# Two expert layers with top-2 gates: dense products over all experts, or picked rows gathered into blocks by expert

### What is the reference?

```python
# first expert layer: 8 experts, top 2, hidden width 512
logits = xf @ Wr.T
topk_w, topk_i = jax.lax.top_k(logits, 2)
gates_k = jax.nn.softmax(topk_w, axis=-1)
gates = zeros((N, 8)).at[arange(N)[:, None], topk_i].add(gates_k)
for e in range(8):
    h = jax.nn.gelu(xf @ W1[e].T, approximate=False)
    out = out + gates[:, e:e + 1] * (h @ W2[e].T)
# second expert layer: 16 experts of hidden width 96, top 2, and a shared one
t = swiglu5(xf @ shared_w1 + shared_b1, ...)        # clips, sigmoid, two products
z = t @ shared_w2 + shared_b2
w, idx = jax.lax.top_k(softmax(xf @ gate_w + gate_b), 2)
w = w / w.sum(-1, keepdims=True)
cw = (one_hot(idx, 16) * w[..., None]).sum(1)
te = swiglu5(einsum('nd,edh->enh', xf, expert_w1) + expert_b1, ...)
y = einsum('ne,end->nd', cw, einsum('enh,ehd->end', te, expert_w2) + expert_b2)
return y + z
```

### What was edited?

The gate stage now keeps the two picks of each token as ones and ranks them: products with a triangle of ones and with ones count the earlier picks of each expert, for each half of the tokens. Each expert's list starts at a multiple of 256 slots, and the expert of each block is stored as an integer. GpSimd scatters the normed rows of the tokens to their two slots in DRAM with indirect DMAs, 64 in all. A fixed number of blocks of 256 slots (23 a half in the first layer, 31 in the second, enough for any picks) is then loaded, transposed, taken through its expert with weights addressed by a register, and stored; GpSimd gathers the two results of each token with 64 further indirect DMAs, ScalarE and VectorE weigh and sum them, and TensorE transposes the sum back. The shared expert runs as sixteen blocks ahead of the others. The lists are filled with zeros ahead of time, and the raw weights are loaded before the layer norm. The diff, cut to its core:

```diff
+def tiles_in_half(experts):
+    return (TOP * N // HALVES + experts * (SLOTS_IN_TILE - 1)) // SLOTS_IN_TILE
...
+            pe.wait_ge(S["masks"], at(5))
+            pe.matmul(bank[:, 3, 0:P], ga_ones, ga_tri, start=True, stop=True)
+            pe.wait_ge(S["both"], at(1))
+            for h in range(HALVES):
+                picked = ga_both[:, h * (HT + 1) * E:(h + 1) * (HT + 1) * E]
+                pe.matmul(bank[:, 1 + h, 0:(HT + 1) * E], ga_tri, picked, start=True, stop=False)
+                for t in range(HT):
+                    last = pe.matmul(bank[:, 1 + h, (t + 1) * E:(HT + 1) * E].rearrange("p (t e) -> p t e", e=E),
+                                     ga_ones, picked[:, t * E:(t + 1) * E].unsqueeze(1).broadcast_to([P, HT - t, E]),
+                                     start=False, stop=(t == HT - 1))
...
+                                 AX_X, ALU.add))
+            link(v.tensor_scalar(base, start, float(SLOTS_IN_TILE), None, ALU.mult))
...
+                link(v.tensor_tensor(key, one, w, ALU.mult))
+                link(v.tensor_reduce(ga_slot[:, k, :], key, AX_X, ALU.add))
+            link(v.tensor_copy(slot_i, ga_slot))
+            for h in range(HALVES):
+                link(v.tensor_tensor(ga_cmp[0:1, h * nt * E:(h + 1) * nt * E].rearrange("p (j e) -> p j e", e=E),
+                                     bank[0:1, 3, 0:nt].unsqueeze(2).broadcast_to([1, nt, E]),
...
+        def rows_filled(sp, h):
+            whole = rows_scr[h].rearrange("(p a) d -> p (a d)", p=P)
+            parts = whole.shape[1] // FILL
+            sp.dma_start(whole.rearrange("p (x f) -> p x f", x=parts),
+                         zeros.bitcast(F32).unsqueeze(1).broadcast_to([P, parts, FILL])).then_inc(s_filled, 16)
...
+        SPARSE_TILES = (HALVES * NT0, HALVES * NT1)
+        RING_IN, RING_OUT, RING_GOT = 6, 3, 4
+        SX, TOTAL, STEP = {}, {}, {}
...
+        def sparse_pool(pool, which):
+            total = SPARSE_TILES[which]
+            for t in range(NT_):
+                h = t // HT
+                for k in range(TOP):
+                    pool.indirect_dma_start(out=rows_scr[h], out_offset=row_index(k, t), in_=ln_n[:, t, :],
+                                            in_offset=None).then_inc(SX[f"placed{h}"], 16)
+            for t in range(NT_):
+                h, r = t // HT, t % RING_GOT
+                if t % HT == 0:
+                    for x in range(RING_OUT):
+                        reached(pool, which, f"stored{x}", ring((h + 1) * total // HALVES, x, RING_OUT))
+                reached(pool, which, "summed", t + 1 - RING_GOT)
+                for k in range(TOP):
+                    pool.indirect_dma_start(out=got_rows[:, r, k, :], out_offset=None, in_=made_scr[h][0:total // HALVES * SLOTS_IN_TILE, :],
+                                            in_offset=row_index(k, t)).then_inc(SX[f"got{r}"], 16)
...
+        def sparse_sp(sp, which):
+            total = SPARSE_TILES[which]
+            nt = total // HALVES
+            def tile_rows(scr, n):
+                j = n % nt
+                return scr[n // nt][j * SLOTS_IN_TILE:(j + 1) * SLOTS_IN_TILE, :].rearrange("(q p) d -> p q d", p=P)
+            def load(n):
+                if n % nt == 0:
+                    reached(sp, which, f"placed{n // nt}", TOP * HT)
+                reached(sp, which, "turned", n + 1 - RING_IN)
+                sp.dma_start(turn_rows[:, n % RING_IN, :, :], tile_rows(rows_scr, n)
+                             ).then_inc(SX[f"loaded{n % RING_IN}"], 16)
+            for n in range(RING_IN - 1):
+                load(n)
+            for n in range(total):
+                if n + RING_IN - 1 < total:
+                    load(n + RING_IN - 1)
+                reached(sp, which, "made", n + 1)
+                sp.dma_start(tile_rows(made_scr, n), made_rows[:, n % RING_OUT, :, :]
+                             ).then_inc(SX[f"stored{n % RING_OUT}"], 16)
...
+        def turn_in(pe, which, n, low):
+            reached(pe, which, f"loaded{n % RING_IN}", n // RING_IN + 1)
+            reached(pe, which, "low", low)
+            for q in range(2):
+                last = pe.transpose(turned_in(n)[:, q * P:(q + 1) * P],
+                                    turn_rows[:, n % RING_IN, q, :], ident[:, :])
+            last.then_inc(SX["turned"], 1)
...
+        def part_scaled(act, which, t):
+            reached(act, which, f"got{t % RING_GOT}", TOP * (t // RING_GOT + 1))
+            reached(act, which, "summed", t - 1)
+            act.activation(part_sum[:, t % 2, :], got_rows[:, t % RING_GOT, 0, :], ACT.Copy,
+                           scale=share[:, 0, t:t + 1]).then_inc(SX["part"], 1)
+        def summed(v, which, t):
+            reached(v, which, "part", t + 1)
+            reached(v, which, "back", t - 1)
+            v.scalar_tensor_tensor(out=both_sum[:, t % 2, :], in0=got_rows[:, t % RING_GOT, 1, :],
...
+        def expert_of(eng, n, top):
+            return eng.value_load(tile_expert[0:1, n:n + 1], min_val=0, max_val=top - 1)
...
+        def moe_pe(pe):
+            total = SPARSE_TILES[0]
+            def up(n):
+                reached(pe, 0, "low", n + 1)
+                reached(pe, 0, "copied", n + 1)
+                for g in range(2):
+                    reached(pe, 0, "act", 2 * (n - 2) + g + 1)
+                    for k in (2 * g, 2 * g + 1):
+                        out = bank[:, 1 + n % 2 * 2 + g, k % 2 * SLOTS_IN_TILE:(k % 2 + 1) * SLOTS_IN_TILE]
+                        high, low = (mo_w[:, n % 2, x, k * P:(k + 1) * P] for x in range(2))
+                        pe.matmul(out, high, mo_h(n, 0), start=True, stop=False)
+                        pe.matmul(out, high, mo_h(n, 1), start=False, stop=False)
+                        last = pe.matmul(out, low, mo_h(n, 0), start=False, stop=True)
+                    last.then_inc(SX["up"], 1)
+            def down(n):
+                e = expert_of(pe, n, E0)
+                reached(pe, 0, "act", 2 * n + 2)
+                reached(pe, 0, "made", n)
+                for q in range(2):
+                    for k in range(FB):
+                        last = pe.matmul(bank[:, 5, q * P:(q + 1) * P],
+                                         mo_r[:, n % 2, k, q * P:(q + 1) * P],
+                                         w_e2_flat[:, bass.ds(e * FF + k * P, P)], start=(k == 0), stop=(k == FB - 1))
+                last.then_inc(SX["down"], 1)
+            turn_in(pe, 0, 0, 0)
+            turn_in(pe, 0, 1, 0)
+            up(0)
+            for n in range(total):
+                if n + 2 < total:
+                    turn_in(pe, 0, n + 2, n + 1)
+                if n + 1 < total:
+                    up(n + 1)
+                down(n)
+                for t in moe_home(n - 1):
+                    turn_back(pe, 0, t)
...
+            for n in range(total):
+                for g in range(2):
+                    reached(act, 0, "up", 2 * n + g + 1)
+                    reached(act, 0, "down", n - 1)
+                    act.activation(mo_r[:, n % 2, 2 * g:2 * g + 2, :].rearrange("p k c -> p (k c)"),
+                                   bank[:, 1 + n % 2 * 2 + g, :], ACT.Gelu).then_inc(SX["act"], 1)
+                if n + 2 < total:
+                    high(n + 2)
+                for t in moe_home(n):
+                    part_scaled(act, 0, t)
...
+        def moe_dve(v):
+            total = SPARSE_TILES[0]
+            w = w_both(0)
+            def copy(n):
+                e = expert_of(v, n, E0)
+                reached(v, 0, "up", 2 * (n - 1))
+                v.tensor_copy(mo_w[:, n % 2, :, :], w[:, :, bass.ds(e * FF, FF)]).then_inc(SX["copied"], 1)
+            def low(n):
+                reached(v, 0, "high", n + 1)
+                v.tensor_tensor(mo_h(n, 1), turned_in(n), mo_h(n, 0), ALU.subtract).then_inc(SX["low"], 1)
...
+            for n in range(total):
+                if n + 2 < total:
+                    copy(n + 2)
+                    low(n + 2)
+                reached(v, 0, "down", n + 1)
+                reached(v, 0, f"stored{n % RING_OUT}", n // RING_OUT)
+                v.tensor_copy(made_rows[:, n % RING_OUT, :, :].rearrange("p q d -> p (q d)"),
+                              bank[:, 5, 0:SLOTS_IN_TILE]).then_inc(SX["made"], 1)
+                for t in moe_home(n):
+                    summed(v, 0, t)
...
+        def swi_pe(pe):
+            total = SHARED + SPARSE_TILES[1]
+            def up(n):
+                i = n - SHARED
+                reached(pe, 1, "low", n + 1)
+                if i >= 0:
+                    reached(pe, 1, "copied", i + 1)
+                passed(pe, "clip_u", n - 2)
+                for g in range(2):
+                    out = bank[0:I1, 1 + n % 3, g * SLOTS_IN_TILE:(g + 1) * SLOTS_IN_TILE]
+                    if i >= 0:
+                        high, low = (sw_w(i)[:, x, g, :] for x in range(2))
+                    else:
```

(217 more changed lines are left out.)

451 lines of the change are left out of this document (193 added, 258 removed).

### What does the profiler show before the change?

The page is one execution under the profiler, slowest core; times in us unless marked ns, Lnnn a source line. Parts: engine busy times, 40 slices in busy tenths (PEclk is TensorE's granted clock), DMA queues, the critical chain, the costliest instruction groups (busy, mean ns, idle before and its releaser), DMA issues.

```text
span 3118.6 us, 46499 instructions
## 1 busy us (share of the span) xinstructions
PE 2436.5 (78%) x11431; PEld 1289.3 (41%) x11431; DVE 2070.9 (66%) x3769; ACT 1281.6 (41%) x1990; POOL 1219.8 (39%) x1257
## 2 busy tenths in 40 slices
PE   2569786499677999999947999984699996367777
PEld 1356534377343233333215666642244442334444
DVE  3745447444545888888872222248699996889998
ACT  1334532245342455555522333332244444145555
POOL 5300102100203688888843000005355554445553
PEclk9779888699786899999967999997799998589999
DMA  3644303543106111111132112114222223233333
GB/s 79 225 119 117 97 7 126 186 118 88 60 0 239 29 41 43 47 37 47 30 111 59 43 42 43 42 43 162 70 56 56 56 56 93 70 78 74 72 71 75
DMA packets 245379, 242.33 MB, mean 78 GB/s; under 512 B 29975, under 2 KB 183881, under 8 KB 244877
## 3 DMA queue, kind: packets, MB, share of 16 engines
q1 hardware_dynamic: 244236, 238.86, 28.5%
q0 software_dynamic: 1024, 2.10, 0.5%
HBM read 147.98 MB, written 92.04 MB: 77 GB/s over the span
## 4 chain that ended last, share of the span: by engine, by line
PE 45%; DVE 22%; issue 13%; SPq 8%; DMA 4%; POOL 4%; ACT 2%; DVEq 1%; POOLq 0%; ACTq 0%; PEldq 0%
PE bank L1663 7%; PE bank L1140 5%; PE bank L1070 5%; PE bank L1134 5%; PE bank L1106 4%; SPq L929 4%; DVE work L1245 2%; PE bank L1606 2%; PE bank L1608 2%; PE bank L1607 2%; DVE work L1899 2%; DVE work L451 2%; PE bank L1433 2%; POOL work L643 2%; PE bank L1440 2%
## 5 line engine op out<-in xcount | busy, mean ns | idle before, releaser
L1198 ACT ACTIVATE work<-bank 128x1024 f32<-128x1024 f32 (+2 forms) x704 | 522.8, 743 | 664.7 <-PE bank L1106 344.8
L1245 DVE TENSOR_REDUCE work<-bank 128x1 f32<-128x512 f32 (+1 forms) x896 | 530.6, 627 | 81.3 <-PE bank L1070 60.2
L900 POOL TENSOR_TENSOR r_work<-work 128x1024 fp32r<-128x1024 f32 (+4 forms) x256 | 425.9, 1664 | 238.0 <-ACT work L1198 237.7
L1070 PE MATMUL bank<-work 96*128 96x512 bf16 (+1 forms) x896 | 335.1, 377 | 58.3 <-DMA work<-v_scr 47.0
L900 DVE TENSOR_TENSOR r_work<-work 128x1024 fp32r<-128x1024 f32 (+3 forms) x256 | 297.2, 1161 | 21.1 <-ACT work L1198 19.6
L1134 PE MATMUL bank<-work 128*64 128x512 bf16 (+1 forms) x896 | 276.8, 378 | 27.6 <-ACT work L1211 22.6
L1140 PE MATMUL bank<-r_work,vr_all 128*64 128x512 f32 (+1 forms) x896 | 297.2, 402 | 0.0
L1106 PE MATMUL bank<-work 99*128 99x512 bf16 (+1 forms) x896 | 269.5, 362 | 0.5 <-ACT work L1198 0.5
L1606 PE MATMUL bank<-r_work 128*128 128x512 f32 (+1 forms) x464 | 249.8, 538 | 14.4 <-DMA work<-in_sb 8.0
L1696 DVE TENSOR_TENSOR work<-bank,work 128x512 f32<-128x512 f32 x64 | 44.2, 691 | 313.1 <-PE bank L1663 313.1
L1687 ACT ACTIVATE work<-bank 128x512 f32<-128x512 f32 x256 | 153.0, 598 | 240.7 <-PE bank L1608 225.1
(11 more groups left out here) (215 smaller groups left out, 4320.5 us busy)
## 6 DMA issues: line engine op xcount, KB each, us to landing
z_scr<-work SPq DMA_DIRECT2D x384, 64.0 KB, 1.9
work<-z_scr SPq DMA_DIRECT2D x96, 256.0 KB, 3.9
work<-g_scr SPq DMA_DIRECT2D x64, 256.0 KB, 4.8
work<-k_stack SPq DMA_DIRECT2D x64, 222.0 KB
work<-q_stack SPq DMA_DIRECT2D x64, 216.0 KB
work<-q_stack SPq DMA_DIRECT2D x64, 192.0 KB
work<-k_stack SPq DMA_DIRECT2D x64, 192.0 KB
work<-g_scr SPq DMA_DIRECT2D x64, 192.0 KB, 5.9
```

The source lines that it names most:

```text
L900: eng.tensor_tensor(R["rest"][t % 4][:, lo:T], R["p"][t % 4][:, lo:T], R["high"][t % 4][:, lo:T], ALU.subtract).then_inc(S[name], 1)
L1070: last = pe.matmul(o[:, 0:w], R["q"][0:sr, j, t * P:(t + 1) * P], R["k"][0:sr, j, k0:k0 + w], start=True, stop=True)
L1198: act.activation(o, x, ACT.Exp, scale=SCALE).then_inc(S["exp"], 1)
L1245: ins = v.tensor_reduce(R["mh"][:, j % 4, t, k0 // CH:k0 // CH + 1], o[:, 0:w], AX_X, ALU.max)
```

### How fast was the old version?

| what | before |
|---|---|
| median of three runs | 3122.65 us (3120.98 to 3122.96) |
| profiled execution, its own time | 3120.66 us |
| profiled execution, span | 3118.6 us |
| PE / DVE busy | 2436.5 / 2070.9 us (78% / 66%) |
| ACT / POOL busy | 1281.6 / 1219.8 us (41% / 39%) |

### Did it help?

Faster: a run takes 5.6% less time than it did.

The median fell from 3121.82 us to 2948.79 us (four runs each, 2943.78 to 2952.96 after): 173 us less, a ratio of 0.9443 with a 95% interval of 0.9428 to 0.9457.

A forecast was written before the change was run, and what follows sets the result against it. It took TensorE (389 of 390 us) to fill the first expert stage and VectorE (349 of 378 us) the second; 3122.65 - 109 - 57 + 10 gave about 2965 us, between 2870 and 3080.

The forecast's parts named there:

- First layer, predicted 109 us less: First expert stage: 40 us scatters, 198 us for 46 blocks, 43 us gathers make 281 us for 390.
- 3.6 us of products a block: First layer, 256 columns: split products 1.4 us, down product about 1.8 us, two transposes about 0.4 us.
- the added 0.7 us a block: First layer: block taken as 4.3 us over 3.6 us, for waits and reading the expert number, which no row prices.
- The exposed scatters and gathers: First layer, GpSimd: first 32 scatters (40 us) ahead of the blocks, last 32 gathers (43 us with landing) behind; others hide.
- 390 us: First expert stage before the change: TensorE busy for 389 of 390 us, the old side of the 109 us.
- Second layer, predicted 57 us less: Second expert stage: 281 us of steps and 40 us of gathers make 321 us for 378.
- 78 steps at 3.6 us: Second layer: 62 blocks and 16 shared ones, each step taken as 3.6 us, make 281 us.
- 40 us of gathers: Second layer: gathers staying behind the last block take 40 us; the scatters hide under the shared steps.
- 2.1 us of VectorE's work: Second layer, a step: five VectorE operations about 1.9 us, 2.1 us with the returning sum.
- the 378 us: Second expert stage before the change: VectorE busy for 349 of 378 us, the old side of the 57 us.
- Ranking, predicted 10 us more: Both gates: ranking lengthens them by about 10 us together.
- The strongest way to the other side: Both expert layers: unhidden 2 us register reads make 359 us and 586 us, about 3310 us in all; slower 0.10.

### Why was the prediction right?

The forecast was 2965 us, between 2870 and 3080 us, faster; the time is 2948.79 us, for 3121.82 us before. The main cause is the first expert layer: TensorE multiplied every token by all eight experts and was busy for 389 of 390 us, and now it multiplies 46 blocks of 256 slots in 163 us. With the first layer routed alone, and the second computed as before, the kernel took 2972.8 us, 151 of the 173 us.

**First layer, predicted 109 us less; 151 us measured with it routed alone, about 5 us of them in the second layer's stage.** The mechanism was right, one size was off. The prediction took 3.6 us of products a block from the spacing of the products before, and then added 0.7 us for waits and for reading the expert's number. Measured are 163.2 us for 46 blocks, 3.55 us each: the added 0.7 us a block did not come, 35 us of the difference. With the expert of each block as a constant (so that blocks may meet another expert's weights) the down products of all blocks took 156.8 us for 157.0 us, so the reads hide. That TensorE still sets the blocks was shown by taking products away: with two split products for three the blocks took 141.4 us, 21.8 us less, as four products of 0.118 us fewer in each of 46 blocks give, and TensorE was again busy for 140.45 us of it. The exposed scatters and gathers were named as 40 and 43 us and measured 43.9 and 47.1 us. A second small error: "390 us" was a window; the stage from its first expert product to its last sum ran about 399 us, from 1672.0 to 2070.9 us.

**Second layer, predicted 57 us less; 24 us measured as the difference of two runs, 35 us between the stage's windows.** The prediction set 78 steps at 3.6 us and 40 us of gathers, 321 us, against 378 us before. Its new side came out: from the first sigmoid (2609.1 us) to the stage's end (2930 us) it is 321 us. This was partly luck. The 3.6 us were an allowance over 2.1 us of VectorE's work; beside ScalarE's like share with two register reads the prediction named nothing that would fill the rest, and the wait for loads not at all. Measured are about 2.6 us in a shared step and 3.7 us in the others, 267.6 us from the first sigmoid to the last where 281 us were set, and the gathers behind the last block took 49 us, not 40. Its old side was wrong: the 378 us were a window that began in the gate, and from the first product (2743.7 us) to the stage's end (3107.4 us) it was 364 us. Outside the sum of this layer, the gate with its ranking took about 52 us, from its first product at 2557 us to the first sigmoid at 2609 us, for about 46 us from 2700.8 us to the first clip at 2746.6 us before. 14 and 6 us less make 37 us of the 57, near the 35 us of the windows. The rest lies between runs: with the first layer alone routed, the second layer's stage took 401 us for 407 us before, for a reason that no run isolates, and four runs of the kernel after the change spread over 9 us.

**Why the second layer gave so little.** It has three eighths of the columns (78 steps of 256 for 104 of 512), and VectorE has 149 us and TensorE, at a granted clock of 0.61, 162 us of work in 230 us of blocks; the rest was waiting. Two limits stand side by side. A block's load is queued behind the store of the block six earlier, which waits for ScalarE; a block is transposed five steps before it is stored, so the load has about one step for its 2.3 us of landing. With eight buffers for six the kernel took 2928.4 us, 20 us less, and most steps were 3.35 us. Behind it lies the loop of ScalarE and VectorE, in which the number of the expert is read three times a step, about 0.3 us for the load alone. With constants for the numbers the kernel took 2921.2 us, 28 us less, with short steps of 2.49 us, and the waits for rows stayed; with both it took 2874.6 us, 74 us less, most steps were 2.49 us, and VectorE was busy for 141 of 158 us. With both, the clock granted to TensorE rose too, from 0.61 to 0.92; at the lower clock TensorE took 2.81 us from one block's transposes to the next where it waited for nothing, and with both the steps were 2.58 us on average, so by an estimate some 14 of the 74 us are owed to the clock. No run separates this, and why the clock rose stays open.

**Ranking, predicted 10 us more; about 7 us measured.** In the second layer the way to the first expert step grew by the 6 us above. In the first it hardly grew: 35.0 us to the first scatter (1634.8 to 1669.8) for 34.2 us to the first expert product (1637.8 to 1672.0). VectorE's own part did grow, from 28.2 us (to 1666.1) to about 34 us (to 1668.7), but GpSimd's first split of the inputs, 3.6 us from 1668.3 to 1671.9, no longer stands behind it. Loading the raw weights early mattered little there: before, GpSimd waited 35.5 us for them and still had them split at 1667.1 us, 1 us behind the gate.

**The strongest way to the other side** was register reads of 2 us each, unhidden, and 3310 us. It did not happen: a load of the number took 0.27 to 0.30 us, with its arithmetic and check about 0.5 us. The Trainium skill, "Runtime: NRT & Kernel Launch", section "Instruction fetch mechanics", gives about 200 ns a register for such a load from HBM; here, from SBUF, the trace shows more, 278 to 303 ns at the median.

**The sum was nearer than its terms.** It came out 16 us above the measured time because errors cancelled, which is luck: the first layer gave about 42 us more and the second about 33 us less than forecast, and the 10 us added for the ranking are already within these measured figures. These make 19 us; the rest is the difference between separate runs.

### What carries over to other kernels?

Where one engine is busy for a whole stage, price a sparse version by that engine's rate in the old trace; here the 0.7 us a block added for waits did not come. Then add the indirect DMAs that nothing hides, here 32 of them ahead of the blocks and 32 behind at 1.25 us each. Measure the old side from the same event to the same event as the new one: a window that began in the gate made 14 us of error. Where no engine is full, count the steps between the issue of a load and its use: a ring of six buffers is one step deep if the load stands behind a store that comes five steps after the use. Two limits of nearly the same length show their worth only when both are lifted: 20 and 28 us alone were 74 us together, with a part of this, not separated, for the clock that rose.

### What did the runs show of the hardware?

Indirect DMAs of 128 rows mostly start 1.25 to 1.27 us apart on GpSimd whether they gather or scatter; the scatters landed in 2.2 to 3.3 us, 2.3 us at the median, for 64 KB. The Trainium skill, "DMA: Bandwidth & Descriptors", section "Anatomy of one DMA — SWDGE (gpsimd) path", fits 2.0 us and a share by bytes, an estimate of about 2.15 us for 64 KB; the scatters' 2.3 us and the gathers' 2.5 us at the median agree roughly.

TensorE's granted clock in the second layer was 0.96 in the window of 378 us before, 0.61 after the change, and 0.92 with eight buffers and constant experts, between its levels of 1.2 and 2.4 GHz (0.5 and 1.0). What sets it is open here. The end of the waits for loaded rows did not raise it: with eight buffers alone these were gone, TensorE was busy for 165 of 211 us, and 0.61 was granted; with both edits it was busy for 109 of 158 us, and 0.92 was granted. At the low level the same six products lie 0.21 us apart in place of 0.12 us. Between 1669.8 and 1713.7 us, where TensorE did nothing, 0.50 was granted.
